# Four-layer cross-attention chain on eight cores: 32 more filler matmuls in the waits of two stretches

## Chip, cores and metric

One Trainium2 chip. The program runs on all 8 of its cores, each core on one of the 8 sequences of the batch, with no exchange between cores. Cores 0 to 3 are one die, 4 to 7 the other. The metric is the device time of the slowest core in microseconds (us); times before and after are medians of repeated runs.

## The reference

A core holds one sequence `x` of 128 tokens x 256 channels and one context of the same shape, and sends `x` through four layers.

```
L0 (non-local block): g = g_w·ctx + g_b ; theta = theta_w·x + theta_b ; phi = phi_w·ctx + phi_b
    y = ((theta^T phi)/256 · g) ; x = batchnorm(w_w·y + w_b) + x
L1 (cross attention, 16 heads of 8): q = Wq·x, k = Wk·ctx, v = Wv·ctx ; softmax ; mean and std of v
    x = instance_norm(x) * std + mean
L2 (decoder block): self attention, cross attention, feed-forward with gelu, each after a layernorm
L3 (RWKV block): xa = layernorm(x) ; sx = xa shifted by one token - xa
    five mixes xm_f = xa + sx * (maa_stack_f + tanh((xa + sx*maa_x)·maa_w1)_f·maa_w2_f)
    w from xm_w (tanh, two products, exp of exp) ; r, k, v, g = products of the other mixes with Wr, Wk, Wv, Wg
    scan over the tokens, group norm, gate, product with Wo ; a second layernorm and a gated feed-forward
```

L0 has no softmax, so `theta^T (phi g)` may be taken as `theta^T · M` with the small matrix M = phi·g^T (64 x 64) formed first; the kernel does that.

## The kernel before

One function, `four_layers`, holds everything. It has one block of straight-line code for each engine: SyncE (SP) issues every weight's DMA at the start, in a written order; TensorE (PE), VectorE (DVE), ScalarE (ACT) and GpSimdE (POOL) run their own hand-written lists and meet only at semaphores (`pe.wait_ge(pg_ready, 1)`). Nothing is reordered by a scheduler: what stands in a block is issued in that order, and an engine that waits holds up all that stands behind. There is one tile per operand, so no outer loop; loops run over heads, halves of the 256 channels (`e`, `c`) and steps of a pipeline.

**Fillers.** `keep_warm(n, bank)` (line 1013) issues n matmuls of the tile FILLER with itself, 128 x 128 by 128 x 256 in bf16, into PSUM bank `bank`. FILLER is set to zero by POOL at line 367 and nothing reads what the fillers write. They stand in the lists where TensorE would otherwise wait. 214 of the 910 matmul records of the kernel before are fillers.

**The entry (L0 and the start of L1), lines 1035 to 1069.** TensorE runs: 15 fillers; PG = ctx·[phi, g] (line 1039) and K (1041), once the context has landed (`ctx_in`); 1 filler; MT = the product of phi and g (1045), after DVE has added the bias to PG (line 648), for which the DMA of `row` must have landed; theta (1048), after the DMA `kq_in`; AT (1050), after ACT has copied MT (462); 2 fillers; y (1054), after ACT has written TH (465) and AT (467); V (1057), after the DMA `vq_in`; Q of the new x, X1 (1063), after DVE has formed X1 (675) from y, the batch norm's terms and X0S (672); then the head-stacking matmuls of K and Q (`stack_fill`, 1023 and 1030) and the first scores (1100).

SP issues the DMAs of that stretch in this order: context and weights of PG and K; `row`; theta, x and the output weights (`kq_in`); `col` (biases by channel, for DVE's chain); head-stacking bits; weights of V and Q (`vq_in`); after them some 9 MB of weights for L2 and L3. ACT issues two small ones of its own.

**The mixes of L3, lines 1333 to 1410.** After the layernorm (`turn_ln(3)`), TensorE runs 15 fillers, the two products with `maa_w1` (1337, 1340), 2 fillers, and five mixes (1348, 1350). DVE turns the mixes for w, v and k into the inputs of the next products (`mix` 884, `mixed` 889), POOL and ACT those for r and g. TensorE takes them as they come: the w product (1356, waits `mixed_wvk` 1), half of v (1362, `mixed_wvk` 2), the second w product (1398, after ACT's tanh), half of k (1362, `mixed_wvk` 3), then `spread(0)` and `spread(1)` (1368, 8 calls), the other halves, r and g (1362 and 1003), and `spread(2)`, `spread(3)` (1368). DVE's scan over the tokens (914) reads what the spreads write.

A call of `mm` on f32 operands shows as two matmul records, one on bf16 as one.

Of the kernel before, what the change touches and what calls it, by code (L numbers as in the profile page):

```python
# [87 lines left out]
def four_layers(nc, first, cols, rows, kv_mask, bits, enc, masks, wh, wo, w_ff1, w_ff2, w3, maa_w1, maa_w2, td_w1, td_w2,  # L88
                sel, gather, out):
    with ExitStack() as stack:  # L90
# [33 lines left out]
        def part_of(name):  # L124
            o, n = FIRST[name]
            return fst[:, o:o + n]
# [176 lines left out]
        def pair(bank):  # L303

            return PS[:, bank, :].rearrange("p (k n) -> p k n", k=2)

        def half(bank, i):

            return PS[:, bank, i * N:(i + 1) * N].rearrange("p (e t) -> p e t", e=2)
# [686 lines left out]
        def _(pe):  # L996
# [15 lines left out]
            def keep_warm(n, bank):  # L1012

                for _ in range(n):
                    mm(pair(bank)[:, 0, :].rearrange("p (r n) -> p r n", r=2), FILLER[:, :], FILLER[:, :].unsqueeze(1).to_broadcast([P, 2, P]),  # L1015
                       start=True, stop=True)
# [22 lines left out]
                last = mm(PS[:, 0, j * 128:(j + 1) * 128], CTX[:, j * 128:(j + 1) * 128], part_of("w_pg"), start=True, stop=True)  # L1039
            last.then_inc(pg_mm, 1)  # L1040
            mm(PS[:, 4, 0:N], part_of("wk"), CTX, start=True, stop=True).then_inc(k_mm, 1)
            keep_warm(1, 7)
            pe.wait_ge(pg_ready, 1)
            for j in range(2):
                last = mm(PS[0:CI, 1, 0:CI], PG[:, j, CI:2 * CI], PG[:, j, 0:CI], start=(j == 0), stop=(j == 1))
            last.then_inc(mt_mm, 1)
            pe.wait_ge(kq_in, 16)
            mm(PS[0:CI, 2, 0:N], part_of("theta"), X0, start=True, stop=True).then_inc(th_mm, 1)
            pe.wait_ge(mt_ready, 1)
            mm(PS[0:CI, 1, CI:CI + 128], MT[:, :], part_of("ww")[0:CI], start=True, stop=True).then_inc(at_mm, 1)  # L1050
            keep_warm(2, 7)
            pe.wait_ge(th_ready, 1)
            pe.wait_ge(at_ready, 1)
            mm(PS[:, 5, 0:N], AT[:, :], TH[:, :], start=True, stop=True).then_inc(y_mm, 1)
            pe.wait_ge(vq_in, 16)
            for j in range(2):
                last = mm(PS[:, 3, j * 128:(j + 1) * 128], CTX[:, j * 128:(j + 1) * 128], part_of("wv"), start=True, stop=True)
# [1 line left out]
            pe.wait_ge(mrow_in, 32)  # L1059
            mm(PS[:, 3, N:N + 1], row[0:1, P:2 * P], ONES[:, 0:1], start=True, stop=True).then_inc(v_mm, 1)  # L1060

            pe.wait_ge(x1_ready, 1)
            mm(PS[:, 5, N:2 * N], part_of("wq"), X1[:, :], start=True, stop=True).then_inc(q_mm, 1)
            pe.wait_ge(bits_in, 16)
# [278 lines left out]
            for f in (MIX_W, MIX_V, MIX_K, MIX_R, MIX_G):  # L1343
                pe.wait_ge(tanh_ready, 2 if f == MIX_G else 1)
                for e in range(2):
                    to = half(MIX_BANK[f], 0)[:, e, :]
                    if f < 4:
                        last = mm(to, MW2[DM * f:DM * f + DM, e * P:(e + 1) * P], TX[DM * f:DM * f + DM, :], start=True, stop=True)
                    else:
                        last = mm(to, MW2B[:, e * P:(e + 1) * P], TXB[:, :], start=True, stop=True)  # L1350
                last.then_inc(mix_mm, 1)
            weight3 = lambda n: lambda c, e: W3[:, c, n, e * P:(e + 1) * P]
            mixed = lambda f: lambda c: XMX[:, f, c, :]
            pe.wait_ge(mixed_wvk, 1)
            for c in range(2):
                last = mm(PS[0:DD, 0, 0:C], TW1[:, c, :], XMX[:, MIX_W, c, :], start=(c == 0), stop=(c == 1))
            last.then_inc(tanh_mm, 1)

            def project_half(to, n, f, e):

                for c in range(2):
                    last = mm(to, W3[:, c, n, e * P:(e + 1) * P], XMX[:, f, c, :], start=(c == 0), stop=(c == 1))
                return last
# [33 lines left out]
            for e in range(2):  # L1397
                last = mm(PS[:, 0, C + e * C:C + (e + 1) * C], TW2[:, e * P:(e + 1) * P], TD[:, :], start=True, stop=True)
            last.then_inc(td2_mm, 1)
            pe.wait_ge(mixed_wvk, 3)  # L1400
            project_half(half(1, 0)[:, 0, :], 1, MIX_K, 0).then_inc(k3_mm, 1)
            pe.wait_ge(v3_ready, 1)
# [152 lines left out]
```

## Time and profile before

| what | value |
|---|---|
| median of 3 runs | 126.36 us (125.65 to 126.85) |
| the profiled execution | 126.41 us |
| its span on the slowest core (core 0), first to last instruction | 124.6 us |
| lies around the span | 1.8 us |
| spans of all cores | 118.9 to 124.6 us |
| mean granted TensorE clock, core 0 | 0.943 |
| TensorE busy, core 0 | 108.1 us, 87% of the span |

The granted clock is a share of 2.4 GHz; it has two levels in this trace, 1.00 (2.4 GHz) and 0.50 (1.2 GHz). In a timeline's row stand the start, the time from the first record's start to the last one's end, engine, line, operation, tiles, form and count, and in brackets the idle time of the engine ahead of it with what ended it. The last record's end is drawn out by the pipeline: a following matmul may start before it.

### The profile page before, as it was taken

The page shows a single profiled execution, that of the slowest core. Times are in us where ns is not written, and L with a number is a line of the kernel's source. Part 1 is how long each engine was busy: PE and PEld are TensorE (multiplying, and loading weights), DVE is VectorE, ACT ScalarE, POOL GpSimd, SP SyncE. Part 2 cuts the span into 40 slices and gives each one's busy share as a digit, 9 for nine tenths or more (in the row PEclk, how much of TensorE's full clock was granted, in tenths as well). Part 3 has the DMA queues.
Part 4 walks back from the last instruction along what each step waited for, and adds up shares of the span by engine and source line. Part 5 has one row for each costly group of instructions (what it writes and reads, how often), then busy time and mean ns, then how long its engine had stood idle before and what let it go on. Part 6 is the DMA issues. An engine that isn't in the chain of part 4 may idle for free.

```text
span 124.6 us, 2408 instructions; the slowest of 8 cores (118.9 to 124.6 us)
## 1 busy us (share of the span) xinstructions
PE 108.1 (87%) x910; PEld 74.9 (60%) x910; DVE 76.2 (61%) x206; ACT 66.1 (53%) x184; POOL 24.4 (20%) x49
## 2 busy tenths in 40 slices
PE   7729998999999976979888889899896999999890
PEld 5513653555447665644665646698674899665580
DVE  4017347998457656997649994400739189953732
ACT  2202047788857417897555987575375622431460
POOL 3001100522581310800003400000007208400000
PEclk9975559999999999999999999999999599999998
DMA  3456899999983000000000000000000000000001
GB/s 92 79 162 106 245 347 296 304 335 318 327 330 153 17 0 0 5 0 0 0 5 0 0 0 5 0 0 0 0 5 0 0 3 5 5 0 0 0 0 42
DMA packets 4094, 9.93 MB, mean 80 GB/s; under 512 B 1041, under 2 KB 2674, under 8 KB 3698
## 3 DMA queue, kind: packets, MB, share of 16 engines
q1 hardware_dynamic: 4072, 9.77, 25.2%
q8 instruction: 7, 0.11, 0.4%
q14 instruction: 5, 0.04, 0.1%
q10 hardware_dynamic: 10, 0.00, 0.0%
HBM read 9.64 MB, written 0.13 MB: 78 GB/s over the span
## 4 chain that ended last, share of the span: by engine, by line
PE 61%; DVE 19%; ACT 8%; DMA 6%; issue 3%; POOL 1%; SPq 1%; DVEq 0%; POOLq 0%; ACTq 0%
PE PS L1015 7%; DMA fst<-in_first_dram 6%; ACT AREA L542 4%; PE PS L1128 4%; PE PS L1368 4%; PE PS L1142 4%; PE PS L1323 3%; PE PS L1329 3%; DVE XH L771 2%; DVE AREA L790 2%; PE PS L1003 2%; DVE NMX L802 2%; PE PS L1267 2%; PE PS L1304 2%; PE PS L1023 2%
## 5 line engine op out<-in xcount | busy, mean ns | idle before, releaser
L1015 PE MATMUL PS<-FILLER 128*128 128x256 bf16 x214 | 31.7, 287 | 1.6 <-POOL FILLER L367 0.9
L1015 PEld LDWEIGHTS PS<-FILLER 128*128 128x128 bf16 x214 | 20.4, 102 | 8.2 <-issue 2.2
L542 ACT ACTIVATE AREA<-AREA,NMX 128x128 f32<-128x128 f32 x32 | 12.3, 387 | 1.8 <-DVE NMX L802 1.8
L689 DVE TENSOR_REDUCE NMX<-PS 128x2 f32<-128x512 f32 x16 | 10.3, 682 | 1.0 <-PE PS L1100 0.9
L497 ACT ACTIVATE AREA<-PS 128x512 f32<-128x512 f32 x16 | 9.0, 596 | 2.4 <-PE PS L1128 2.0
L410 POOL TENSOR_TENSOR AREA<-AREA,FILL 128x512 f32<-128x512 f32 x4 | 5.0, 1276 | 20.8 <-DVE AREA L790 20.8
L1290 PE MATMUL PS<-IDENT,AREA 128*128 128x128 f32 x32 | 5.2, 285 | 1.8 <-ACT AREA L542 1.8
L790 DVE SCALAR_TENSOR_TENSOR AREA<-PS,MASKS 128x512 f32<-128x512 f32 x8 | 5.5, 686 | 1.6 <-PE PS L1249 1.6
L431 POOL TENSOR_TENSOR WORK<-WORK,SX 128x256 f32<-128x256 f32 x2 | 1.4, 725 | 24.4 <-ACT WORK L578 24.4
L542 ACT ACTIVATION_READ_ACCUMULATOR AREA<-AREA,NMX 128x1 f32 x32 | 6.0, 186 | 0.0
L525 ACT ACTIVATE LNX<-PS,col 128x128 f32<-128x128 f32 x5 | 2.3, 458 | 6.6 <-PE PS L1206 6.6
L1290 PEld LDWEIGHTS PS<-IDENT,AREA 128*128 128x128 f32 x32 | 3.4, 140 | 4.0 <-ACT AREA L542 4.0
L802 DVE TENSOR_REDUCE NMX<-AREA 128x4 f32<-128x512 f32 x8 | 5.5, 684 | 0.5 <-POOL AREA L410 0.5
L1128 PE MATMUL PS<-QS,KS 64*128 64x256 bf16 x32 | 5.5, 272 | 0.2 <-ACT QS L491 0.2
L1100 PE MATMUL PS<-KS,QS 64*128 64x256 bf16 x32 | 5.0, 271 | 0.3 <-ACT QS L483 0.2
L471 ACT ACTIVATE KS<-PS,col 128x512 bf16<-128x512 f32 x3 | 2.0, 691 | 6.2 <-PE PS L1030 6.2
L1249 PE MATMUL PS<-KT,QT 32*128 32x128 f32 x64 | 4.0, 320 | 1.1 <-ACT QT L531 0.9
L1142 PE MATMUL PS<-AREA,VV 128*32 128x256 f32 x64 | 4.9, 390 | 0.0
L1368 PE MATMUL PS<-V,SEL 128*128 128x127 f32 x32 | 4.9, 319 | 0.0
L1368 PEld LDWEIGHTS PS<-V,SEL 128*128 128x128 f32 x32 | 4.8, 239 | 0.0
L875 DVE COPY LNX<-ENC 128x2 f32<-128x2 f32 x2 | 0.2, 169 | 7.4 <-PE PS L1329 7.4
L914 DVE TENSOR_TENSOR_SCAN AREA<-WORK,PS 128x512 f32<-128x512 f32 (+1 forms) x5 | 4.8, 989 | 0.0
(275 smaller groups left out, 228.1 us busy)
## 6 DMA issues: line engine op xcount, KB each, us to landing
W<-in_w_ff_dram SPq DMA_DIRECT2D x2, 1024.0 KB, 14.1
W<-in_w_dram SPq DMA_DIRECT2D x1, 2048.0 KB, 17.6
WH<-in_wh_dram SPq DMA_DIRECT2D x2, 768.0 KB, 12.7
SEL<-in_sel_dram SPq DMA_DIRECT2D x1, 704.0 KB, 17.8
row<-in_rows_dram SPq DMA_DIRECT2D x1, 640.0 KB, 14.9
WO<-in_wo_dram SPq DMA_DIRECT2D x1, 512.0 KB, 13.7
BITS<-in_bits_dram SPq DMA_DIRECT2D x2, 192.0 KB
fst<-in_first_dram SPq DMA_DIRECT2D x1, 256.0 KB, 2.6
```

Source lines behind the costliest of these rows:

```text
L410: g.tensor_tensor(SM[:, a, hs, :], SM[:, a, hs, :], FILL[:, a, :].unsqueeze(1).to_broadcast([P, 4, C]), ALU.add).then_inc(sc_filled, 1)
L497: s.activation(PT[:, h, :, :], pair(3 + h % 2), ACT.Exp, scale=float(D1) ** -0.5).then_inc(t_exp, 1)
L542: last = s.activation(SM[:, a, h, :], SM[:, a, h, :], ACT.Exp, bias=NMX2[:, a, h:h + 1], accum_out=RS2[:, a, n:n + 1])
L689: v.tensor_reduce(NMX[:, :, h], pair(h % 3), AX.X, ALU.max, negate=True).then_inc(s_max, 1)
L790: v.scalar_tensor_tensor(out=SM[:, a, 4 * k:4 * k + 4, :], in0=PS[:, 4 * (k % 2):4 * (k % 2) + G, 0:C], scalar=float(D2) ** -0.5, in1=MASK ...
L802: v.tensor_reduce(NMX2[:, a, 4 * k:4 * k + 4], SM[:, a, 4 * k:4 * k + 4, :], AX.X, ALU.max, negate=True).then_inc(sc_nmax, 1)
L1015: mm(pair(bank)[:, 0, :].rearrange("p (r n) -> p r n", r=2), FILLER[:, :], FILLER[:, :].unsqueeze(1).to_broadcast([P, 2, P]), start=True, ...
L1100: last = mm(PS[:, h % 3, q * N:(q + 1) * N], QS[r:r + ROWS1, m, q * 128:(q + 1) * 128], KS[r:r + ROWS1, m, :], start=True, stop=True)
L1128: last = mm(PS[:, 3 + h % 2, k * N:(k + 1) * N], KS[r:r + ROWS1, m, k * 128:(k + 1) * 128], QS[r:r + ROWS1, m, :], start=True, stop=True)
L1142: last = mm(PS[32 * i:32 * i + 32, 6 + j % 2, (j // 2) * N:(j // 2 + 1) * N], VV[:, k, VC * h:VC * h + 32], PT[:, h, k, :], start=(k == 0) ...
L1290: last = tr(PS[:, bank, g * C:(g + 1) * C], SM[:, a, 4 * k + g, :], IDENT[:, :])
L1368: last = mm(quarter(SPREAD_BANK[k])[:, j, 1:C], SEL[:, 3 + G * (k % 2) + j, :], V3[:, k // 2, 0:C - 1], start=True, stop=True)
```

## The change

Seven calls of `keep_warm` are added or enlarged, all on TensorE's list: 20 more fillers in the entry, into PSUM bank 7 (1 becomes 9 before the wait for PG; 4 new before theta; 2 become 3 before y; 5 new before V; 2 new before Q), and 12 more in the mixes of L3, into bank 2 (7 before the w product, 3 before v, 2 before k). Nothing else is touched.

```diff
             mm(PS[:, 4, 0:N], part_of("wk"), CTX, start=True, stop=True).then_inc(k_mm, 1)
-            keep_warm(1, 7)
+            keep_warm(9, 7)
             pe.wait_ge(pg_ready, 1)
...
             last.then_inc(mt_mm, 1)
+            keep_warm(4, 7)
             pe.wait_ge(kq_in, 16)
...
-            keep_warm(2, 7)
+            keep_warm(3, 7)
             pe.wait_ge(th_ready, 1)
             pe.wait_ge(at_ready, 1)
             mm(PS[:, 5, 0:N], AT[:, :], TH[:, :], start=True, stop=True).then_inc(y_mm, 1)
+            keep_warm(5, 7)
             pe.wait_ge(vq_in, 16)
...
+            keep_warm(2, 7)
             pe.wait_ge(x1_ready, 1)
...
                 last.then_inc(mix_mm, 1)
+            keep_warm(7, 2)
...
             pe.wait_ge(mixed_wvk, 1)
...
             last.then_inc(tanh_mm, 1)
+            keep_warm(3, 2)
...
             last.then_inc(td2_mm, 1)
+            keep_warm(2, 2)
             pe.wait_ge(mixed_wvk, 3)
```

TensorE's list in the entry, as it stood (fst holds context, x and the entry's weights; a row is a run of equal calls):

```order
L1041 MATMUL PS<-fst 128x256
L1015 MATMUL PS<-FILLER 128x256
L1045 MATMUL PS<-PG 64x64 x2
L1048 MATMUL PS<-fst 64x256
L1050 MATMUL PS<-fst,MT 64x128
L1015 MATMUL PS<-FILLER 128x256 x2
L1054 MATMUL PS<-TH,AT 128x256
L1057 MATMUL PS<-fst 128x128 x2
L1060 MATMUL PS<-ONES,row 128x1
L1063 MATMUL PS<-X,fst 128x256
```

and as it stands after the change (line numbers behind the edits are larger by up to 3):

```order
L1041 MATMUL PS<-fst 128x256
L1015 MATMUL PS<-FILLER 128x256 x9
L1045 MATMUL PS<-PG 64x64 x2
L1015 MATMUL PS<-FILLER 128x256 x4
L1049 MATMUL PS<-fst 64x256
L1051 MATMUL PS<-fst,MT 64x128
L1015 MATMUL PS<-FILLER 128x256 x3
L1055 MATMUL PS<-TH,AT 128x256
L1015 MATMUL PS<-FILLER 128x256 x5
L1059 MATMUL PS<-fst 128x128 x2
L1062 MATMUL PS<-ONES,row 128x1
L1015 MATMUL PS<-FILLER 128x256 x2
```

The order of the other matmuls is kept; each wait of the entry has fillers ahead of it now.

TensorE's list at the mixes of L3 as it stood (WORK holds the mixed inputs, TW and W the weights, V and SEL the spread's operands):

```order
L1350 MATMUL PS<-TXB,MW2B 128x128 x2
L1356 MATMUL PS<-WORK,TW 64x128 x2
L1362 MATMUL PS<-WORK,W 128x128 x2
L1398 MATMUL PS<-TD,TW 128x128 x2
L1362 MATMUL PS<-WORK,W 128x128 x2
L1368 MATMUL PS<-V,SEL 128x127 x8
```

and after the change:

```order
L1353 MATMUL PS<-TXB,MW2B 128x128 x2
L1015 MATMUL PS<-FILLER 128x256 x7
L1360 MATMUL PS<-WORK,TW 64x128 x2
L1015 MATMUL PS<-FILLER 128x256 x3
L1367 MATMUL PS<-WORK,W 128x128 x2
L1403 MATMUL PS<-TD,TW 128x128 x2
L1015 MATMUL PS<-FILLER 128x256 x2
L1367 MATMUL PS<-WORK,W 128x128 x2
L1373 MATMUL PS<-V,SEL 128x127 x8
```

Here too only fillers come in, one group ahead of each of the three waits for DVE's mixes. The lists of the other engines are the same.

## Rows read from the trace of the kernel before

**Rows 1.** All cores: us from first to last instruction, mean granted TensorE clock.

```profile
core 0: 124.6 us, clock 0.943
...
core 3: 119.3 us, clock 0.986
...
core 5: 118.9 us, clock 0.983
core 6: 124.0 us, clock 0.943
```

**Rows 2.** The page, core 0: granted clock in 40 slices; the chain by engine.

```profile
PEclk9975559999999999999999999999999599999998
...
PE 61%; DVE 19%; ACT 8%; DMA 6%; issue 3%; POOL 1%; SPq 1%; DVEq 0%; POOLq 0%; ACTq 0%
```

**Rows 3.** Stretches of core 0: length; busy PE, PEld, DVE, ACT, POOL; PEclk; DMA share, GB/s.

```profile
5.50:7.90 2.40, 0.45 (x4) 0.31 (x4) 0.42 (x1) 0.17 (x1) 0.00 (x0) 1.00 0.58 156
7.90:18.10 10.20, 8.96 (x59) 4.63 (x63) 5.12 (x16) 1.56 (x5) 1.47 (x3) 0.50 0.75 217
93.70:96.60 2.90, 1.89 (x13) 1.45 (x12) 2.80 (x8) 1.44 (x6) 2.27 (x3) 1.00 0.00 0
96.60:100.00 3.40, 3.20 (x16) 3.08 (x15) 0.60 (x3) 1.88 (x4) 0.79 (x1) 0.50 0.00 0
```

**Rows 4.** Timeline of PE on core 0, entry.

```profile
0.93 3.38 PE L1015 MATMUL PS<-FILLER 128*128 128x256 bf16 x15 [0.93 <-POOL FILLER L367]
...
7.25 0.45 PE L1045 MATMUL PS<-PG 128*64 128x64 f32 x4 [1.82 <-DVE PG L648]
9.14 1.12 PE L1048 MATMUL PS<-fst 128*64 128x256 f32 x2 [1.44 <-DMA fst<-in_first_dram]
...
19.38 0.40 PE L1100 MATMUL PS<-KS,QS 64*128 64x256 bf16 x4
```

**Rows 5.** Timeline of DVE on core 0, entry.

```profile
6.77 0.42 DVE L648 TENSOR_TENSOR PG<-PS,row 128x256 f32<-128x256 f32 x1 [2.10 <-DMA row<-in_rows_dram]
...
11.57 0.35 DVE L672 TENSOR_SCALAR X0S<-fst,bn 128x256 f32<-128x256 f32 x1
```

**Rows 6.** Timeline of PE on core 0, mixes of L3.

```profile
89.38 1.80 PE L1015 MATMUL PS<-FILLER 128*128 128x256 bf16 x15
...
92.53 0.75 PE L1348 MATMUL PS<-TX,MW 32*128 32x128 f32 x16
...
94.40 0.65 PE L1356 MATMUL PS<-WORK,TW 128*64 128x128 f32 x4 [0.69 <-DVE WORK L889]
95.37 0.71 PE L1362 MATMUL PS<-WORK,W 128*128 128x128 f32 x4 [0.33 <-DVE WORK L889]
...
96.93 1.22 PE L1362 MATMUL PS<-WORK,W 128*128 128x128 f32 x4 [0.20 <-DVE WORK L889]
...
102.52 1.95 PE L1368 MATMUL PS<-V,SEL 128*128 128x127 f32 x16
```

**Rows 7.** Timeline of PE on core 5, entry.

```profile
6.31 0.60 PE L1048 MATMUL PS<-fst 128*64 128x256 f32 x2
...
7.78 0.67 PE L1054 MATMUL PS<-TH,AT 64*128 64x256 f32 x2 [0.19 <-ACT AT L467]
8.91 0.71 PE L1057 MATMUL PS<-fst 128*128 128x128 f32 x4 [0.46 <-DMA fst<-in_first_dram]
...
13.54 0.40 PE L1100 MATMUL PS<-KS,QS 64*128 64x256 bf16 x4
```

**Rows 8.** A stretch of core 5, the entry (columns as in rows 3).

```profile
6.30:13.50 7.20, 6.36 (x81) 3.50 (x79) 5.73 (x17) 2.11 (x5) 1.47 (x3) 1.00 0.93 240
```

**Rows 9.** Timeline of PE on core 3, mixes of L3.

```profile
88.70 0.75 PE L1348 MATMUL PS<-TX,MW 32*128 32x128 f32 x16
...
97.23 1.95 PE L1368 MATMUL PS<-V,SEL 128*128 128x127 f32 x16
```

**Rows 10.** A stretch of core 3, the mixes of L3 (columns as in rows 3).

```profile
89.90:92.80 2.90, 1.90 (x12) 1.45 (x12) 2.80 (x8) 1.41 (x6) 2.27 (x3) 1.00 0.00 0
```

## Prediction

> **What bounds the kernel now.** I read the cores first, since the time is that of the slowest: core 0 takes 124.6 us, core 5 takes 118.9 [rows 1]. All run the same program, so 5.7 us lie in what a core meets, not in what it does. The granted clock goes with the spans: 0.943 on core 0 and on core 6 (124.0 us), 0.986 and 0.983 on the short ones. The page's slices of core 0 show where the clock is missing: early, in slices four to six of 40, and once more in slice 32; the chain that ended last is 61% TensorE [rows 2]. So a slow TensorE clock is on the path.
>
> The stretches say what TensorE did before each fall. Before the first it stood nearly idle: 0.45 us busy in 2.40, at clock 1.00; then 10.20 us at 0.50 [rows 3]. Before the second it was busy 1.89 of 2.90 us; then 3.40 us at 0.50. The timeline names the idle time: 1.82 us for DVE's PG and 1.44 us for the DMA that brings theta's operands [rows 4]; DVE itself had waited 2.10 us for the DMA of `row` [rows 5]. In the mixes of L3 the waits are short, 0.69, 0.33 and 0.20 us, all for DVE [rows 6].
>
> **What each fall costs.** *Entry.* From theta's start to the first scores core 0 takes 19.38 − 9.14 = 10.24 us [rows 4], nearly all of it at half clock. Core 5, at clock 1.00 there [rows 8], takes 13.54 − 6.31 = 7.23 us for the same list [rows 7]. The difference is 3.0 us. *Mixes.* From the first mix to `spread(2)` core 0 takes 102.52 − 92.53 = 9.99 us [rows 6]; core 3, whose clock did not fall there, 97.23 − 88.70 = 8.53 us [rows 9]. The difference is 1.46 us, and behind that point both need the same: 124.6 − 102.52 = 22.08 and 119.3 − 97.23 = 22.07 us.
>
> **The change, part by part.** A filler at full clock costs 1.80 / 15 = 0.12 us [rows 6]; the first 15, at the start of the program, take 3.38 / 15 = 0.225 us each [rows 4], which I read as half clock. Both include the pipeline's tail, so they are a little high.
>
> *Ahead of theta* (8 more before PG's wait, 4 before theta's): 8 x 0.12 = 0.96 us lies in the 1.82 us wait for PG, 4 x 0.12 = 0.48 us in the 1.44 us wait for theta's DMA. Both waits end with a DMA that a filler does not touch, so on core 0 they cost nothing. That cover is missing on a core whose data land early; it is bounded below.
>
> *From theta to the first scores*: core 5's 7.23 us hold 0.46 us for V's DMA and 0.19 us ahead of y [rows 7]. The third filler before y (0.12) fits into the 0.19. The five before V and the two before Q, 7 x 0.12 = 0.84 us, I count in full on core 0, where I expect V's weights to have landed by then, so that the 0.46 goes: 7.23 − 0.46 + 0.84 = 7.61 us, and the first scores at 9.14 + 7.61 = 16.75 in place of 19.38. DVE does not hold that up: its X0S ends at 11.57 + 0.35 = 11.92 [rows 5] and hangs on DMAs and DVE alone, while V would start at 9.14 + (8.91 − 6.31) − 0.46 + 0.60 = 11.88 and Q come behind it. The entry gains 2.63 us; it would be 3.0 if a wait as core 5's hid the fillers. I take 2.63, the full price.
>
> *Mixes.* 7 x 0.12 = 0.84 us against 0.69 idle, 3 x 0.12 = 0.36 against 0.33, 2 x 0.12 = 0.24 against 0.20 [rows 6]: 0.15 + 0.03 + 0.04 = 0.22 us too much if all of it adds up, on every core. Against it stand 1.46 us on each core whose clock fell there. At the most the 12 cost 1.44 us, if no wait took any; by themselves they can gain nothing, since they take the place of no work.
>
> *Does the clock stay?* What I add is work of the kind that brought the clock up in the first place: after the first 15 fillers and the products behind them, the stretch from 5.50 us has 1.00 [rows 3]. In the mixes it seems to take little: core 3 had 1.90 us busy in the same 2.90 us and its clock stayed [rows 10], core 0 had 1.89 and fell [rows 3]. Where it goes either way already, I expect work in every gap to keep it up. In the entry, nine fillers leave some 0.9 us of the first wait open and four some 1.0 us of the second; from theta on TensorE is then busy without a real gap. That is much denser than 0.45 in 2.40, but it is the weaker of the two cases.
>
> The sum on the profiled execution: 126.41 − 2.63 − 1.46 + 0.22 = 122.54 us; that execution stands 0.05 us above the median, so 122.5. Core 0's span becomes 120.7. Core 6 (124.0 us, at the same mean clock) I expect to win about the same and stay below. Core 5 wins nothing in the entry and pays there at most 20 x 0.12 = 2.4 us, less what its waits hide: 118.9 + 2.4 + 0.2 = 121.5 us at the very worst, or 123.3 as a time, and more likely under 120. What is late next is the DMAs that feed the entry, which no filler moves. The later weights are not: SP issues all of them without waiting for TensorE.
>
> **A page against the sum.** Fillers make all eight cores denser at once. On core 0 every stretch read has a granted clock of 1.00 or 0.50 [rows 3], with trains of 15 fillers before them. The Trainium skill, "TensorE: Matmul & The Clock Gate", Part 1, tells of a current limiter that takes a whole die to 13/16 of the clock when several of its cores run dense matmuls, though not on all-zero operands; FILLER is all zero, so the trace and that exception agree. If a die did slow down by 3 parts in 16, TensorE's 61% of 124.6 us [rows 2] would take 16/13 as long, 17 us more: about 140 us, a rival of 2%.
>
> The same page ("Why this matters for your kernels") names long idle gaps of TensorE as what lowers the clock; by it the gaps of 0.69 us and less in the mixes would not be the cause there. The trace, with a fall right behind just those gaps [rows 3, 6], speaks against it. That is rival 2.
>
> **Rivals.**
> 1. *The entry falls for a part.* On one of eight cores a gap that stays open lowers the clock for about a third of the 10.2 us. A third of 2.63 is 0.9 us, and the 8 fillers from theta to Q at half clock cost another 8 x 0.105 = 0.84: up to 1.7 us above the forecast, 123.4 to 124.3. For it: the 0.9 and 1.0 us left open. Against it: the rest of the stretch is full. Chance 0.17.
> 2. *The mixes fall as before*, because something else than the short gaps lowers the clock there. Then 1.46 us do not come: 124.0 us. For it: the gaps are short. Against it: core 3, with the same gaps, shows how near the edge this stretch lies. Chance 0.09.
> 3. *The entry falls as before, the mixes are cured.* 126.41 − 1.24 = 125.2, and up to 8 x 0.225 = 1.8 us of fillers at half clock between theta and Q: 125.2 to 127.0, centre 126. The change then does half of what it says. Chance 0.09.
> 4. *Slower: the fillers are only work.* Both falls stay. Between theta and Q TensorE has hardly a gap at half clock, so 8 fillers there cost 1.8 us, and the mixes pay 0.22: 128.4 us. It decides where the clock has gone before theta starts: from then on each filler is paid double and hides nothing. For it: TensorE was so idle before the fall, and the fillers of the first wait end some 0.9 us before PG comes. Against it: they triple the busy time there. Chance 0.05.
>
> **How the numbers follow.** Forecast 0.58 (own range 121.2 to 123.4: 1.3 below, if data land earlier on core 0 and fillers hide; 0.9 above, for a core 5 that pays all). Rivals 0.17, 0.09, 0.09, 0.05, the limiter 0.02. About 1% of 126.4, 1.26 us, is what a measurement of this kernel can tell from no change, so under 125.1 is faster: forecast, rivals 1 and 2, less a little for their tails, 0.82. Within 1%: most of rival 3, 0.11. Slower: rival 4, the limiter and the end of 3: 0.07. The range from 120.8 to 125.4 holds the forecast, rivals 1 and 2 and the lowest of rival 3.
>
> **What would show it.** Right: granted clock 1.00 from about 5 us on to the end of the mixes on all cores, or nearly all; core 0's first scores some 7.6 us after theta's start; first mix to `spread(2)` in 8.5 to 8.8 us on every core; the cores' spans closer together, since the short ones pay and the long ones win. Wrong: a stretch at 0.50 anywhere between PG and the first scores of the slowest core (rivals 1, 3, 4); one behind the mixes (rival 2); longer waits for the DMAs of `row` and theta's operands (then they set the entry's end, and 16.75 moves with theta's start).

## The result and the profile after

The changed kernel takes 121.79 us (median of 4 runs, 121.66 to 122.50) against 126.15 us before (4 runs, 125.65 to 126.85): ratio 0.967, 95% interval 0.959 to 0.974. The ratios take only executions in the fast state, so they are not the quotients of the medians, and by them experiments 5 to 8 below (0.973 to 0.985) come out unclear against before at 2%. The change touches eight calls of `keep_warm`, five in the entry and three in the mixes, and not seven. The profiled execution took 121.76 us, with a span of 120.0 us on its slowest core, now core 6.

All cores, as in [rows 1]: us from first to last instruction and mean granted clock.

```profile
core 0: 119.7 us, clock 1.000
...
core 2: 117.8 us, clock 1.000
...
core 5: 119.2 us, clock 1.000
core 6: 120.0 us, clock 1.000
```

The cores now lie within 2.2 us of each other, where they lay 5.7 apart. The long ones lost 4 to 5 us, core 5 is 0.3 longer. The page of the slowest core, as in [rows 2]: granted clock in 40 slices, and the chain by engine.

```profile
PEclk9999999999999999999999999999999999999999
...
PE 62%; DVE 17%; ACT 8%; DMA 6%; issue 3%; POOL 1%; SPq 1%; DVEq 0%; POOLq 0%; ACTq 0%
```

Both holes in the clock are gone, and the chain is still TensorE's. This is not one lucky execution: in the 25 executions of the kernel before that were timed beside the experiments below, the mean clock lay under 0.99 on 160 of 200 cores, and in the 10 executions of the changed kernel on none of 80 (the lowest is 0.995). Stretches of core 6, columns as in [rows 3]:

```profile
5.50:7.90 2.40, 1.36 (x13) 1.00 (x12) 0.72 (x2) 0.00 (x0) 0.00 (x0) 1.00 0.73 162
7.90:16.20 8.30, 7.74 (x94) 4.64 (x92) 5.61 (x17) 2.11 (x5) 1.47 (x3) 1.00 0.73 206
89.90:94.30 4.40, 4.40 (x40) 3.36 (x34) 3.50 (x9) 2.36 (x8) 3.07 (x4) 1.00 0.00 0
94.30:98.00 3.70, 3.70 (x36) 3.70 (x34) 2.75 (x6) 1.76 (x5) 0.00 (x0) 1.00 0.01 2
```

In the 2.40 us that ended with the fall before, TensorE is busy 1.36 us in place of 0.45, and what follows runs at 1.00. In the mixes it is busy without a gap.

Timeline of PE on core 6, the entry, against [rows 4, 7]:

```profile
7.68 0.45 PE L1045 MATMUL PS<-PG 128*64 128x64 f32 x4 [1.03 <-DVE PG L648]
8.06 0.61 PE L1015 MATMUL PS<-FILLER 128*128 128x256 bf16 x4
8.95 0.65 PE L1049 MATMUL PS<-fst 128*64 128x256 f32 x2 [0.28 <-DMA fst<-in_first_dram]
...
10.48 0.67 PE L1055 MATMUL PS<-TH,AT 64*128 64x256 f32 x2
...
11.63 0.61 PE L1059 MATMUL PS<-fst 128*128 128x128 f32 x4
...
16.21 0.40 PE L1103 MATMUL PS<-KS,QS 64*128 64x256 bf16 x4
```

Theta to first scores is 16.21 − 8.95 = 7.26 us, where core 0 took 10.24 before. The waits ahead of theta end with the same DMAs as before (that of `row`, by way of DVE, and that of theta's operands), and 1.03 and 0.28 us of them stay open.

Timeline of PE on core 6, the mixes, against [rows 6, 9]:

```profile
89.36 0.75 PE L1351 MATMUL PS<-TX,MW 32*128 32x128 f32 x16
...
91.34 0.65 PE L1360 MATMUL PS<-WORK,TW 128*64 128x128 f32 x4
...
93.76 0.71 PE L1367 MATMUL PS<-WORK,W 128*128 128x128 f32 x4
...
97.89 1.95 PE L1373 MATMUL PS<-V,SEL 128*128 128x127 f32 x16
```

First mix to `spread(2)` is 97.89 − 89.36 = 8.53 us, exactly core 3's time without any fillers. The w product comes 0.11 us later behind the first mix than before (1.98 against 94.40 − 92.53 = 1.87), but the half of k comes at 4.40 us in both: DVE's mix for k sets that moment. DVE's last row of it, on core 0 before and then on core 6 after:

```profile
95.87 1.00 DVE L889 TENSOR_TENSOR WORK<-WORK,LNX 128x256 f32<-128x256 f32 x1
```

```profile
92.71 1.00 DVE L889 TENSOR_TENSOR WORK<-WORK,LNX 128x256 f32<-128x256 f32 x1
```

It ends 96.87 − 92.53 = 4.34 us behind the first mix before and 93.71 − 89.36 = 4.35 us behind it after. The fillers' excess is absorbed ahead of it.

### The profile page after: what moved, and what is told of

It is laid out like the page before. It is cut to its first block, busy times and chain, and to the rows that moved or that the text cites. A ratio compares the mean times of both kernels' runs of the same rounds, so it can differ in the third digit from the quotient of the medians.

```text
span 120.0 us, 2472 instructions; the slowest of 8 cores (117.8 to 120.0 us)
## 1 busy us (share of the span) xinstructions
PE 106.5 (89%) x942; PEld 74.8 (62%) x942; DVE 76.2 (64%) x206; ACT 66.0 (55%) x184; POOL 24.3 (20%) x49
## 4 chain that ended last, share of the span: by engine, by line
PE 62%; DVE 17%; ACT 8%; DMA 6%; issue 3%; POOL 1%; SPq 1%; DVEq 0%; POOLq 0%; ACTq 0%
PE PS L1015 9%; DMA fst<-in_first_dram 6%; ACT AREA L542 4%; PE PS L1131 4%; PE PS L1145 4%; PE PS L1326 3%; PE PS L1373 3%; PE PS L1332 3%; DVE XH L771 2%; DVE AREA L790 2%; PE PS L1003 2%; DVE NMX L802 2%; PE PS L1270 2%; PE PS L1307 2%; PE PS L1103 2%
## 5 line engine op out<-in xcount | busy, mean ns | idle before, releaser
L1015 PE MATMUL PS<-FILLER 128*128 128x256 bf16 x246 | 35.7, 282 | 1.6 <-POOL FILLER L367 0.9
L1015 PEld LDWEIGHTS PS<-FILLER 128*128 128x128 bf16 x246 | 23.0, 101 | 9.0 <-issue 2.5
L1252 PEld LDWEIGHTS PS<-KT,QT 32*128 32x128 f32 x64 | 2.6, 182 | 2.7 <-issue 2.5
L1131 PEld LDWEIGHTS PS<-QS,KS 64*128 64x128 bf16 x32 | 1.8, 94 | 3.7 <-ACT AREA L497 1.8
```

The lines of the kernel that those rows point to most:

```text
L1131: last = mm(PS[:, 3 + h % 2, k * N:(k + 1) * N], KS[r:r + ROWS1, m, k * 128:(k + 1) * 128], QS[r:r + ROWS1, m, :], start=True, stop=True)
L1252: last = mm(PS[:, 4 * (t % 2) + g, 0:C], QT[32 * g:32 * g + 32, a, t, :], KT[32 * g:32 * g + 32, a, t // 2, :], start=True, stop=True)
```

## Experiments

Four theories were open: that each stretch loses the clock by its own gaps; that the second fall is a consequence of the first; that dense work on the path is what counts, or only the fillers ahead of theta; and that the operands of the fillers matter. Times of before beside them are medians of runs on the same chip (three series, of 7, 7 and 11 runs). Those runs scatter, from 124.81 to 126.67 us beside experiments 1 to 4 and from 123.54 to 127.44 beside 5 to 8, so tenths of a us in a difference from before mean little; the spans and stretches of the cores say more. The edits shown are against the changed kernel.

**1. Only the entry's fillers.** The mixes are as in the kernel before.

```diff
-            keep_warm(7, 2)
...
-            keep_warm(3, 2)
...
-            keep_warm(2, 2)
```

> Only the 20 entry fillers; the 12 in the mixes are left out. My theory (each stretch loses the clock by its own gaps): the entry stays at clock 1.00 as with the whole change, and the mixes fall again on the cores where they fell before, with first mix to spread(2) at about 10.0 us there and 8.5 us elsewhere; time 121.8 + 1.46 = about 123.2 us. Rival (the second fall is only a consequence of the first, by the moment at which the mixes come, and not of the gaps): no fall in the mixes, 121.8 us or a little less.

Measured: 123.7 us (123.2 to 124.3), before 125.9. In the profiled execution the entry kept its clock on all eight cores. The mixes fell on three. Stretches of core 0, then of core 3:

```profile
89.90:93.10 3.20, 2.18 (x15) 1.56 (x13) 3.10 (x9) 1.69 (x6) 2.27 (x3) 1.00 0.00 0
93.30:96.60 3.30, 3.18 (x15) 3.18 (x16) 0.51 (x4) 1.84 (x4) 0.65 (x1) 0.50 0.00 0
```

```profile
89.90:93.10 3.20, 2.18 (x19) 1.63 (x16) 2.99 (x9) 1.65 (x6) 2.04 (x3) 1.00 0.00 0
93.30:96.60 3.30, 3.10 (x28) 2.94 (x27) 1.76 (x6) 1.88 (x4) 0.82 (x2) 1.00 0.00 0
```

Both were busy 2.18 of 3.20 us, and only core 0 fell; its first mix to `spread(2)` took 10.05 us, core 3's 8.52. So the second fall does not need the first. The trace of before says the same: core 5 kept its clock in the entry [rows 8], and the one hole in its clock is at the mixes, while cores 3 and 4 fell in the entry alone. Granted clock of core 5 there:

```profile
PEclk9999999999999999999999999999998699999999
```

That a stretch falls by its own gaps agrees with this, but the gaps alone do not decide: core 3 has the same waits of 0.69, 0.33 and 0.20 us as core 0, and kept its clock. The three cores that fell span 121.1 to 121.5 us, the other five 119.4 to 119.9.

**2. Only the mixes' fillers.** The entry is as in the kernel before.

```diff
-            keep_warm(9, 7)
+            keep_warm(1, 7)
...
-            keep_warm(4, 7)
...
-            keep_warm(3, 7)
+            keep_warm(2, 7)
...
-            keep_warm(5, 7)
...
-            keep_warm(2, 7)
```

> Only the 12 mixes fillers. My theory: the entry falls as before, for 3.4 to 10 us on the cores whose data come late; the mixes stay at clock 1.00 with 8.5 us on every core (the fillers cost 0.0 to 0.2 us); time 126.15 - 1.46 = about 124.7 us. Rival (the second fall follows from the first): the mixes fall as before in spite of the fillers, 126.2 us.

Measured: 124.44 us (124.32 to 124.76), before 125.9. That the difference is 1.46 us, the term of the mixes to the digit, is chance, as the runs of before scatter by more. What shows the cure is that the mixes take 8.52 or 8.53 us on all eight cores of the profiled execution. The entry fell on six. Stretches of core 5, its slowest core, and PE's rows at theta, Q and the first scores:

```profile
5.20:7.40 2.20, 0.01 (x1) 0.00 (x0) 0.02 (x1) 0.00 (x0) 0.00 (x0) 1.00 0.66 148
7.40:17.60 10.20, 9.54 (x63) 5.21 (x67) 5.73 (x18) 1.84 (x5) 1.22 (x3) 0.50 0.76 214
```

```profile
8.54 1.10 PE L1048 MATMUL PS<-fst 128*64 128x256 f32 x2
...
13.54 1.22 PE L1063 MATMUL PS<-X,fst 128*128 128x256 f32 x2
...
18.83 0.40 PE L1100 MATMUL PS<-KS,QS 64*128 64x256 bf16 x4
```

This is [rows 3] over again, on core 5, which was the shortest in the profile of before: the late data move from core to core between executions. Theta to first scores is 10.29 us there, 5.00 to Q and 5.29 behind it.

**3. In the entry only the fillers ahead of theta.** The mixes are filled.

```diff
-            keep_warm(3, 7)
+            keep_warm(2, 7)
...
-            keep_warm(5, 7)
...
-            keep_warm(2, 7)
```

> The mixes fillers and, in the entry, only the 12 that stand ahead of theta (9 and 4); those from theta on are as in the kernel before (2 before y, none before V and Q). If the clock is decided by the wait for PG and theta alone: clock 1.00 through the entry, and without 8 fillers on the path theta to first scores in 6.8 to 7.2 us in place of 7.26: about 121.4 us, a little faster than the whole change. If the fillers from theta on are needed too: a fall between y and the stacking on some cores, 1 to 1.5 us there: 122.5 to 123.3 us.

Measured: median 121.61 us, but in two groups, 120.95 to 121.61 and 123.07 to 123.37; before 125.9. Both forecasts came, in different executions. Where the clock held, theta to first scores took 6.67 to 7.00 us; the profiled execution has two cores where it fell. PE's timeline at V on cores 3 and 0 of it, and a stretch of core 3:

```profile
12.15 0.71 PE L1058 MATMUL PS<-fst 128*128 128x128 f32 x4 [1.12 <-DMA fst<-in_first_dram]
```

```profile
10.46 1.05 PE L1058 MATMUL PS<-fst 128*128 128x128 f32 x4 [1.41 <-DMA fst<-in_first_dram]
```

```profile
14.40:17.70 3.30, 3.30 (x46) 1.51 (x36) 1.58 (x4) 1.27 (x2) 0.29 (x1) 0.50 0.89 288
```

On core 3 V's weights came 1.12 us late, and the clock fell behind that wait. Core 0 waited 1.41 us at the same place, had waited only 0.20 us ahead of y and not at all for PG or theta, and its clock fell at about 10.6 us, so no wait for PG is needed for a fall. The trace of before had this case too, and the prediction passed over it: core 3 waited only 0.32 us for PG there and not at all for theta, and its clock fell for some 3.4 us behind the wait for V.

```profile
9.84 0.71 PE L1057 MATMUL PS<-fst 128*128 128x128 f32 x4 [1.13 <-DMA fst<-in_first_dram]
```

The five fillers before V are there for this DMA. They cost on cores where V is in time and insure those where it is not.

**4. In the entry only the fillers from theta on.** The mixes are filled.

```diff
-            keep_warm(9, 7)
+            keep_warm(1, 7)
...
-            keep_warm(4, 7)
```

> The mixes fillers and, in the entry, only those from theta on (3 before y, 5 before V, 2 before Q); the 12 ahead of theta are left out. My theory (rivals 3 and 4 of the prediction made real for the entry): the clock falls before theta on the cores whose data come late, and the fillers behind it run at half clock on the path; the entry of these cores is 0 to 1.8 us longer than in the kernel before, time 124.7 to 126.5 us, centre 125.5. Rival (dense work from theta on is what counts, and the wait ahead of it does not): near 121.8 us.

Measured: median 124.44 us; three executions took 123.99 to 124.75, one 513.61 (see the last section). Before 125.9. The profile is of the long one, but cores 2 to 5 ran in it as usual, and cores 4 and 5 fell. Core 4, stretches, and PE's rows at theta, Q and the first scores:

```profile
5.20:8.20 3.00, 0.87 (x7) 0.34 (x5) 0.42 (x1) 0.22 (x1) 0.00 (x0) 1.00 0.72 181
8.30:15.10 6.80, 6.77 (x23) 4.02 (x24) 3.44 (x12) 0.74 (x2) 0.57 (x1) 0.50 0.98 242
15.10:18.40 3.30, 3.16 (x64) 1.77 (x63) 2.15 (x5) 1.27 (x2) 0.85 (x2) 1.00 1.02 329
```

```profile
8.33 1.11 PE L1048 MATMUL PS<-fst 128*64 128x256 f32 x2 [0.49 <-DMA fst<-in_first_dram]
...
14.84 0.73 PE L1065 MATMUL PS<-X,fst 128*128 128x256 f32 x2
...
18.47 0.40 PE L1102 MATMUL PS<-KS,QS 64*128 64x256 bf16 x4
```

The clock falls before theta, so dense work behind it does not replace the fillers ahead. The time, 124.0 to 124.75 us, lies at the low end of what I expected or below it, and is that of experiment 2. The eight fillers at half clock are paid all the same: theta to Q takes 6.51 us, against 5.00 on core 5 of experiment 2, so they cost 1.51. But the low stretch is 6.80 us in place of 10.20, and Q to first scores takes 3.63 us in place of 5.29, which gives 1.66 back. Together it is 10.14 us, against 10.29 in experiment 2 and 10.24 before. That the fillers brought the clock back sooner is not shown: on core 1 of experiment 2 the low stretch lasted some 6.8 us (8.9 to 15.7) without them.

**5. Fillers of data.** The whole change, with the context's first 128 columns in place of zeros from the second train of fillers on; POOL rounds them to bf16.

```diff
+        FILLER_D = sb("FILLER_D", [P, P], BF16)
...
             g.memset(V2[:, :, :, :], 0.0).then_inc(cleared, 1)
+            pool.wait_ge(ctx_in, 16)
+            g.tensor_copy(FILLER_D[:, :], CTX[:, 0:P]).then_inc(cleared, 1)
...
+                FILLER = filler[0]
...
+            pe.wait_ge(cleared, 3)
+            filler[0] = FILLER_D
             keep_warm(9, 7)
```

> The whole change, but all fillers behind the first 15 multiply 128 columns of the context, rounded to bf16 by POOL, in place of zeros. My theory: what the operands hold does not matter in a run of this length: 121.8 us, clock 1.00 in the entry and the mixes. Rival (the Trainium skill's current limiter, from which all-zero operands are exempt): stretches at a granted clock of about 0.81 on whole dies, in the trains of fillers and behind them, and several us more, up to some 140 us if it held throughout.

Measured: 121.71 us (121.61 to 121.95), where the whole change took 121.79; before 125.65. The mean granted clock of the profiled execution is 0.997 to 1.000 on every core, for example on core 3 (stretches as before):

```profile
4.50:16.00 11.50, 9.29 (x105) 5.72 (x104) 6.23 (x19) 2.12 (x5) 1.18 (x2) 1.00 0.61 165
16.00:90.00 74.00, 67.27 (x608) 45.21 (x609) 48.70 (x123) 51.01 (x146) 14.97 (x33) 1.00 0.31 102
```

No die slowed down. In this kernel it makes no difference that can be measured whether the fillers multiply zeros or data.

**6. Two fillers before V in place of five.**

```diff
-            keep_warm(5, 7)
+            keep_warm(2, 7)
             pe.wait_ge(vq_in, 16)
```

> The whole change, with 2 fillers in place of 5 before V's wait. It prices a filler on the path: where V's weights are there in time, theta to first scores falls from 7.26 by 3 x 0.11 = 0.33 us to about 6.9 us. If V's weights come late on a core, 2 fillers leave up to 1 us of that wait open; I expect a fall of the clock on one core in some executions, as with none: median 121.5 to 121.8 us, single executions up to 123.3.

Measured: 121.89 us (121.72 to 122.00), before 125.65. Theta to first scores is 6.93 or 6.94 us on seven cores: three fillers are 0.33 us, 0.11 each, as expected. The fall that I expected in some executions did not come: the mean clock is 0.996 or more on every core of all four. Yet the time is that of the whole change. In the profiled execution theta's operands came late on core 4:

```profile
9.42 0.65 PE L1049 MATMUL PS<-fst 128*64 128x256 f32 x2 [0.82 <-DMA fst<-in_first_dram]
```

The latest core sets the end, and its theta started at 9.42 us here, at 8.95 in the profile of the whole change: that varies by more than these 0.33 us.

**7. V's DMA earlier, no fillers for it.** As experiment 3, and SP issues V's and Q's weights ahead of K's stacking bits.

```diff
+            first_part("wv", "wq").then_inc(vq_in, 16)
             sp.dma_start(BITS[:, half_bits:], each(bits[:, half_bits:])).then_inc(bits_in, 16)
-            first_part("wv", "wq").then_inc(vq_in, 16)
```

> As with the 12 fillers ahead of theta alone (none before V and Q, 2 before y, mixes filled), and SP issues the DMA of V's and Q's weights ahead of the head-stacking bits of K instead of behind them. If the falls of that kernel came from the wait for V's weights, they now go: theta to first scores 6.7 us on every core, about 121.0 us with single executions close together (within 0.5 us). If they came from too little work in general, the falls stay: single executions up to 123.4 us.

Measured: 121.11, 121.30 and 121.37 us, and one execution of 125.99; before 125.65. The profile is of the long one. No core waits for V in it any more, but core 4 fell at another place:

```profile
8.71 0.44 PE L1045 MATMUL PS<-PG 128*64 128x64 f32 x4 [1.79 <-DVE PG L648]
```

```profile
8.00:18.00 10.00, 9.29 (x56) 4.94 (x56) 5.44 (x17) 0.96 (x3) 1.42 (x3) 0.56 0.99 300
```

The wait for PG was still open for 1.79 us behind nine fillers, the clock fell behind it, and theta to first scores took 10.42 us. Yet core 6 of the same execution kept its clock over an equal wait:

```profile
8.01 0.44 PE L1045 MATMUL PS<-PG 128*64 128x64 f32 x4 [1.78 <-DVE PG L648]
```

With V's DMA in its new place there was no fall at V, in four executions here and five of experiment 9, against three cores in five executions of experiment 3. That the wait for PG lowered core 4's clock is likely, but not shown.

**8. Overfilled.** 24 fillers in place of 9 before PG.

> The whole change, with 24 fillers in place of 9 before the wait for PG. It takes the cover away from the fillers ahead of theta: 24 x 0.11 = 2.6 us from K's end at 5.0 to 5.8 us, so PG's product starts at 7.6 to 8.5 us on every core, also where PG is ready at 7.2. Theta then starts at 8.5 to 9.4 in place of 8.2 to 9.0: about 0.4 us more on the slowest core, 122.2 us. If fillers cost nothing even there: 121.8.

Measured: 122.71 us (122.54 to 122.75), before 125.65. The slowest core, core 7:

```profile
5.81 3.22 PE L1015 MATMUL PS<-FILLER 128*128 128x256 bf16 x24
8.97 0.45 PE L1045 MATMUL PS<-PG 128*64 128x64 f32 x4
```

No core waits for PG any more, each is held up by its own fillers. The time is 0.9 us above the 121.79 of the whole change, and 0.7 above its time in experiment 10; I had expected 0.4. On core 7 the 24 fillers take 8.97 − 5.81 = 3.16 us, on core 1 7.89 − 5.18 = 2.71. TensorE was still slow on core 7 when they began: K's product just ahead took 1.06 us there and 0.60 on core 1. I had priced all 24 at 0.11. The four executions lie within 0.2 us, and the mean clock of every core is 1.000 in all of them.

**9 and 10. Fourteen before PG, V's DMA first, none on the path; and the whole change beside it.**

```diff
+            first_part("wv", "wq").then_inc(vq_in, 16)
             sp.dma_start(BITS[:, half_bits:], each(bits[:, half_bits:])).then_inc(bits_in, 16)
-            first_part("wv", "wq").then_inc(vq_in, 16)
...
-            keep_warm(9, 7)
+            keep_warm(14, 7)
...
-            keep_warm(3, 7)
+            keep_warm(2, 7)
...
-            keep_warm(5, 7)
...
-            keep_warm(2, 7)
```

> 14 fillers ahead of PG's wait in place of 9, 4 ahead of theta, 2 before y, none before V and Q, the mixes filled, and the DMA of V's and Q's weights issued ahead of the head-stacking bits of K. The one fall of the kernel with V's DMA first came in a wait for PG that nine fillers left open for 1.79 us; five more cover 0.55 us of it. If waits left open are what lowers the clock: no fall, theta to first scores 6.7 us on every core, 121.0 to 121.3 us, all executions within 0.6 us. If some core still falls: single executions of 123 to 126 us, and the whole change is the safer one.

> The whole change again, beside the version above on the same chip: 121.8 us, all executions within 1 us, theta to first scores 7.26 us. It shows whether the shorter path of the version above is worth anything that can be measured.

Measured on one chip: 121.05 us (5 runs, 120.96 to 121.40) for the new version, 122.0 us (6 runs, 121.27 to 122.81) for the whole change, 126.05 before; ratios to before 0.963 (0.956 to 0.970) and 0.970 (0.963 to 0.977). On the slowest core of the new version, core 5, timeline of PE:

```profile
5.81 2.19 PE L1015 MATMUL PS<-FILLER 128*128 128x256 bf16 x14
7.93 0.45 PE L1045 MATMUL PS<-PG 128*64 128x64 f32 x4
...
8.85 0.65 PE L1049 MATMUL PS<-fst 128*64 128x256 f32 x2
```

No core fell in any of the eleven executions of either version (mean clock 0.996 or more), and the spread of the times is 0.4 us against 1.5. The intervals of the two ratios overlap; the medians differ by 0.95 us. What made the profiled execution of the whole change its longest is V again, on core 7:

```profile
12.47 0.71 PE L1059 MATMUL PS<-fst 128*128 128x128 f32 x4 [0.69 <-DMA fst<-in_first_dram]
```

Five fillers did not cover the wait for V's weights, the clock held all the same, and theta to first scores took 17.16 − 8.94 = 8.22 us in place of the 7.26 that I expected. Which part of the new version's lead comes from V's DMA, from the shorter path and from the 14 fillers is not separated. Nor is it shown that the 14 fillers prevented a fall, as nine let through one core in four executions of experiment 7 and none in ten of the whole change.

## Why the forecast came out as it did

The forecast was 122.5 us, the profiled execution took 121.76. Point by point:

*That the two falls are the cost* holds. With fillers in the mixes alone these take 8.52 or 8.53 us on every core and the entry still falls (experiment 2); without them a core that falls takes 10.05 − 8.52 = 1.53 us more for the same list (experiment 1), against the 1.46 worked out from [rows 6, 9].

*The entry's term, 2.63 us,* was a little small. Theta to first scores is 7.26 us, not 7.61. Without the eight fillers it takes 6.67 us (experiments 3 and 7), where the sum had 7.23 − 0.46 = 6.77, so 0.10 of the difference is in the list itself. I charged 0.12 for each of seven fillers. Experiment 6 prices one at 0.11, so the five before V cost 0.55, which leaves 0.04 for the one before y and the two before Q together. The one before y lies in ACT's wait, as [rows 7] had it. The two before Q I had counted in full; beside experiment 3 they put Q off by 0.13 us (V to Q takes 1.08 in place of 0.95), and 0.11 of it comes back behind Q (3.50 in place of 3.61 to the first scores). In all that is 0.35 of the 0.78 us between 122.54 and 121.76.

*The mixes' excess, 0.22 us,* was the step that missed: it is 0.00. Adding three excesses was wrong, because the half of k waits for DVE's mix, and what the first seven fillers delay is made good there.

*Theta's start* was taken from [rows 4] as 9.14; the latest core of the profiled execution starts it at 8.95, 0.19 us earlier. This part is luck, as it hangs on which data are late in an execution. The three differences add up to 0.76 us.

*Core 5* was bounded at 121.5 us at worst; it has 119.2. It pays 15.46 − 13.54 = 1.92 us in the entry, nearly all of it ahead of theta, where its data came early: the nine fillers before PG alone took 7.28 − 5.81 = 1.47 us, 0.16 each. But it also wins in the mixes, 10.07 − 8.52 = 1.55 us, which the bound left out although its mean clock of 0.983 in [rows 1] told of a fall.

*Rival 1*, a fall in a part of the entry, was not seen in any of the ten executions of the change, but it is what happens in experiments 3 and 7, where part of the cover is gone. *Rival 4's price* of 1.8 us was near what eight fillers behind a fall take (1.51 in experiment 4), but left out that the clock can come back sooner, which there gave 1.66 back. *The limiter* that the prediction cites did not come, and its exception for zeros is not the reason here, since data gave the same time (experiment 5). Long idle gaps, which the Trainium skill, "TensorE: Matmul & The Clock Gate", "Why this matters for your kernels", names as what lowers the clock, are not what lowered it in the mixes: in experiment 1 core 0 fell with no gap above 0.69 us.

*That the first fillers bring the clock up* cannot be read from the rows that the prediction names. In the trace of before the record gives a clock of 1.00 from 0.00 us on, on core 0, although the first 15 fillers take 0.225 us each, twice the later price. Their length speaks for half clock at the start; the record does not show it.

What stays open is which gap lowers the clock and which does not: core 4 fell with PG's wait open for 1.79 us in experiment 7, core 6 beside it had 1.78 us and core 1 of the changed kernel 1.80 us open there and did not, and cores 0 and 3 of experiment 1 were equally busy. No run here settles that. What the runs show is that with the whole set of fillers no fall was seen, and that with part of it left out cores fell again in experiments 1 to 4 and 7.

## What to carry to other kernels

When cores that run the same program differ by some per cent, compare their granted clock first, and take the price of a fall from a core that did not have it, over the same list of instructions. Put a filler group ahead of every wait that ends with a DMA or another engine, sized to the wait's usual length, because the late one changes from execution to execution; here a group that ended ahead of its wait cost nothing, and one that outlasted it cost 0.11 us for each filler, or up to 0.16 right at the start. Once the clock holds, try whether fillers on the path can go and the late DMA can be brought forward instead; here that gave 0.95 us more, with intervals that still overlap.

## What was not expected of the hardware

In one of the four executions of experiment 4, four cores took some 511 us instead of 118 to 122. On core 0 the first 15 fillers took 9.76 us, 0.65 each, where 0.225 is usual, and the mean granted clock of that core is 1.000 in the record:

```profile
0.93 9.76 PE L1015 MATMUL PS<-FILLER 128*128 128x256 bf16 x15 [0.93 <-POOL FILLER L367]
```

This slowing sets in before the first instruction that the experiment changes. "TensorE: Matmul & The Clock Gate" of the Trainium skill, Part 1, warns that the clock's events in a trace are not always reliable; the record here agrees with that. It did not come again, and its cause is not known.
